# Inverse square roots by one Newton step and one third-order step, in a gated delta-net and expert-layer kernel

**Trace summary.** One profiled execution on the slowest core, in us unless ns is written; L12 is line 12 of the kernel. 1 busy time (PEld: TensorE's weight loads), 2 busy tenths in 40 slices (PEclk: granted clock), 3 DMA queues, 4 the chain that ended last, 5 costly groups with the idle time before them and its releaser, 6 DMA issues. The chain is left out here.

```text
span 2352.7 us, 50334 instructions
## 1 busy us (share of the span) xinstructions
PE 2130.1 (91%) x16226; PEld 1895.0 (81%) x16226; DVE 1773.0 (75%) x4277; ACT 1052.1 (45%) x2216; POOL 687.8 (29%) x1092
## 2 busy tenths in 40 slices
PE   4679999999999999999999998613799999999998
PEld 4468888888888888888888887512699999999887
DVE  6678888888888888888888887377577666666653
ACT  2334454444444544444445443202455555555542
POOL 0113232332332323323323232000434443344332
PEclk9789999999999999999999999856899999999999
DMA  5321212222222122121221221001444545454331
GB/s 190 114 35 37 57 36 48 44 37 53 39 41 53 36 48 44 37 54 39 43 52 36 48 42 26 8 7 56 153 157 165 188 150 168 143 176 166 125 120 19
DMA packets 307783, 181.71 MB, mean 77 GB/s; under 512 B 244716, under 2 KB 286064, under 8 KB 298512
## 3 DMA queue, kind: packets, MB, share of 16 engines
q1 hardware_dynamic: 255184, 149.21, 22.2%
q0 software_dynamic: 11280, 29.31, 4.4%
q10 hardware_dynamic: 41264, 2.51, 1.1%
HBM read 150.23 MB, written 32.51 MB: 78 GB/s over the span
## 5 line engine op out<-in xcount | busy, mean ns | idle before, releaser
L631 DVE TENSOR_TENSOR w_lo<-w_raw,w_hi 128x512 fp32r<-128x512 f32 x288 | 190.2, 688 | 3.9
L767 PE MATMUL ps_back<-w_hi,eh_hi 128*128 128x256 f32 x624 | 180.0, 289 | 3.2 <-DVE eh_lo L641 3.2
L767 PE MATMUL ps_back<-w_lo,eh_hi 128*128 128x256 f32 x624 | 176.5, 283 | 0.0
L767 PE MATMUL ps_back<-w_hi,eh_lo 128*128 128x256 f32 x624 | 176.4, 283 | 0.0
L721 ACT ACTIVATE w_hi<-w_raw 128x512 fp32r<-128x512 f32 x288 | 169.5, 626 | 0.0
L733 ACT ACTIVATE sact<-ps_inva 128x512 f32<-128x512 f32 (+1 forms) x96 | 49.7, 517 | 236.3 <-PE ps_inva L767 207.1
L1284 ACT ACTIVATE v_s<-ps_front 128x512 f32<-128x512 f32 x64 | 38.1, 595 | 237.9 <-PE ps_front L767 237.9
L1284 ACT ACTIVATE g_s<-ps_front 128x512 f32<-128x512 f32 x64 | 38.2, 598 | 225.8 <-PE ps_front L767 215.8
L1901 PE MATMUL ps_front<-kqT_t 128*128 128x256 f32 x512 | 129.2, 396 | 8.9 <-DVE aP L1585 8.9
L767 PE MATMUL ps_inva<-xT_hi,w_hi 128*128 128x512 f32 (+1 forms) x384 | 135.2, 352 | 1.7 <-DVE xT_lo L636 1.7
L1957 PE MATMUL ps_back<-state,kqT_t 128*128 128x128 f32 x1024 | 132.4, 279 | 3.2 <-DVE r_s L1657 1.7
(11 more groups left out here) (381 smaller groups left out, 6603.2 us busy)
## 6 DMA issues: line engine op xcount, KB each, us to landing
w_raw<-L_ffn_W_gate_dram SPq DMA_DIRECT2D x24, 1024.0 KB
w_raw<-L_ffn_W_up_dram SPq DMA_DIRECT2D x24, 1024.0 KB
w_raw<-L_ffn_W_down_dram SPq DMA_DIRECT2D x24, 1024.0 KB
dT<-alphaT_d SPq DMA_DIRECT2D x32, 512.0 KB, 3.7
x_all<-L_attn_x_dram SPq DMA_DIRECT2D x4, 1024.0 KB, 9.9
hTr<-hT_d SPq DMA_DIRECT2D x32, 128.0 KB, 3.7
lt_d<-aP SPq DMA_DIRECT2D x256, 8.0 KB, 1.5
xi<-low_d SPq DMA_DIRECT2D x32, 128.0 KB
```

The costliest lines, as they stand in the source:

```text
L631: V.tensor_tensor(piece(w_lo[p], m).bitcast(F32R), piece(w_raw, m), piece(w_hi[p], m), ALU.subtract).then_inc(split[n], 1)
L767: ins = MM(out_, w[a].bitcast(F32R), x[b].bitcast(F32R), start=start and n == 0, stop=stop and n == 2)
```

**Old kernel.**

- median of 3 runs: 2355.87 us (2354.88 to 2356.85)
- the profiled execution, its own time: 2354.47 us
- its span: 2352.7 us
- PE (TensorE) busy: 2130.1 us, 91%
- DVE (VectorE) busy: 1773.0 us, 75%
- ACT (ScalarE) busy: 1052.1 us, 45%
- POOL (GpSimd) busy: 687.8 us, 29%
- PE busy between 800 and 900 us: 99.16 us
- DVE busy between 800 and 900 us: 87.07 us

**Computes.**

```python
def gated_delta_net(h, ...):
    q = l2norm(silu(h @ Wq)); k = l2norm(silu(h @ Wk)); v = silu(h @ Wv)
    beta = sigmoid(h @ Wb); alpha = exp(-exp(A_log) * softplus(h @ Wa + dt_bias))
    def step(S, inp):                       # over the 512 tokens of a sequence
        S = S * a_t; kv = k_t @ S
        delta = (v_t - kv) * b_t
        S = S + outer(k_t, delta)
        return S, q_t @ S * DK ** -0.5
    return (rms_norm(o) * o_norm_w * silu(h @ Wg)) @ Wo
def _L0_attn_ref(x, ...):
    x = x + gated_delta_net(rms_norm(x), ...)
    return x + square(relu(rms_norm(x) @ W_fc)) @ W_proj
x = x + _L0_attn_ref(_layernorm(x), ...)
x = x + _L0_ffn_ref(_layernorm(x), ...)     # Sinkhorn routing, top 2 of 8 experts
```

**Patch.** VectorE's `root` in the loop and behind it becomes one Newton step and one step of third order, whose constants absorb the scale of a first step that is not normalized: ten linked instructions become eight. The two roots ahead of the loop keep the old form under a new name, `row_root`. GpSimd's `newton` gets the same shape: seven instructions become six, and its result carries the factor -256/3 that the next operation divides out. The counts that the semaphores wait for follow.

```diff
-NEWTON = -8192.0
+NEWTON = -256 / 3
...
-        N_NORM, N_ROW, N_M, N_O, N_LANE, N_PAIR, N_LATE = 13, 8, 6, 2, 13, 4, 33
+        N_NORM, N_ROW, N_M, N_O, N_LANE, N_PAIR, N_LATE = 11, 7, 5, 2, 13, 4, 27
...
             def newton(v, r, a, chain, n):
                 first_root(v, r, chain, n + 1)
-                c = 1.0
-                for k in range(3):
-                    m = n + 2 * k + 1
-                    link(pool.tensor_scalar(a, r, r, v, ALU.mult, ALU.mult), chain, m + 1)
-                    last = pool.tensor_scalar(r, a, -3.0 * c * c, r, ALU.add, ALU.mult)
-                    if k < 2:
-                        link(last, chain, m + 2)
-                    c *= -2.0 * c * c
-                assert c == NEWTON
-                return last
+                link(pool.tensor_scalar(a, r, r, v, ALU.mult, ALU.mult), chain, n + 2)
+                link(pool.tensor_scalar(r, a, -3.0, r, ALU.add, ALU.mult), chain, n + 3)
+                link(pool.tensor_scalar(a, r, r, v, ALU.mult, ALU.mult), chain, n + 4)
+                link(pool.tensor_scalar(a, a, -40 / 3, a, ALU.add, ALU.mult), chain, n + 5)
+                return pool.tensor_scalar(r, a, 80.0, r, ALU.add, ALU.mult)
...
             def root(ch, v, r, a):
                 ch.link(V.tensor_scalar(r.bitcast(I32), v.bitcast(I32), -0.5, ROOT_MAGIC, ALU.mult, ALU.add))
+                ch.link(V.scalar_tensor_tensor(a, r, -0.1875, r, ALU.mult, ALU.mult))
+                ch.link(V.tensor_tensor(a, a, v, ALU.mult))
+                ch.link(V.scalar_tensor_tensor(r, a, 0.5625, r, ALU.add, ALU.mult))
+                ch.link(V.scalar_tensor_tensor(a, r, 64 / 9, r, ALU.mult, ALU.mult))
+                ch.link(V.tensor_tensor(a, a, v, ALU.mult))
+                ch.link(V.scalar_tensor_tensor(a, a, -10 / 3, a, ALU.add, ALU.mult))
+                ch.link(V.scalar_tensor_tensor(r, a, 5.0, r, ALU.add, ALU.mult))
+
+            def row_root(ch, v, r, a):
+                ch.link(V.tensor_scalar(r.bitcast(I32), v.bitcast(I32), -0.5, ROOT_MAGIC, ALU.mult, ALU.add))
                 for _ in range(3):
                     ch.link(V.scalar_tensor_tensor(a, r, -0.5, r, ALU.mult, ALU.mult))
                     ch.link(V.tensor_tensor(a, a, v, ALU.mult))
                     ch.link(V.scalar_tensor_tensor(r, a, 1.5, r, ALU.add, ALU.mult))
...
-            root(ch, pv, pr, pa)
+            row_root(ch, pv, pr, pa)
...
-            root(ch, pms, pr2, pa)
+            row_root(ch, pms, pr2, pa)
```

More of the change, by code:

```diff
@@ L1187, in x_root @@
                 link(pool.tensor_scalar(xrow_v[:, 0:1], bag[:, 1:2], LN_EPS, None, ALU.add), x_pool, n)
-                link(newton(xrow_v[:, 0:1], xrow_r[:, 0:1], xrow_r[:, 1:2], x_pool, n), x_pool, n + 7)
+                link(newton(xrow_v[:, 0:1], xrow_r[:, 0:1], xrow_r[:, 1:2], x_pool, n), x_pool, n + 6)
                 pool.tensor_scalar(xrow_r[:, 0:1], xrow_r[:, 0:1], 1.0 / NEWTON, None, ALU.mult).then_inc(xr_ready, 1)
@@ L1211, in scaled_v @@
                     pool.wait_ge(front_evac[n], f_evac(f, FU_V + n))
-                pool.wait_ge(norm_dve, N_NORM * f + 12)
+                pool.wait_ge(norm_dve, N_NORM * f + 10)
                 pool.sem_inc(pool_turn, 1)
```

**After the run.** Run time went down by 0.76%.

| | before | after |
|---|---|---|
| median, first measurement | 2356.18 us (4 runs, 2354.88 to 2356.85) | 2338.22 us (4 runs, 2337.21 to 2341.96) |
| ratio | | 0.9924, 95% interval 0.9908 to 0.9939 |
| the profiled execution, its own time | 2354.47 us | 2339.08 us |
| its span | 2352.7 us | 2337.3 us |
| DVE busy | 1773.0 us | 1763.4 us |

The kernel is 0.8% faster in this measurement: 18 us.

A forecast was written before the change was run, and what follows sets the result against it. The prediction took TensorE as nearly full in the attention loop, meeting VectorE once per step. Gains of 6 + 3 + 1.3, about 10 us, were rounded down to 9, giving 2347 us, range 2341 to 2354.

The forecast's parts named there:

- Where VectorE meets TensorE: Attention loop: VectorE runs unbroken from the hid_lo subtraction; the root lies ahead of the o_s and delta product handovers.
- 0.21 us for each linked instruction: VectorE's root: two of ten linked instructions removed, each starting 0.21 us after the one before, so handovers come 0.42 us earlier.
- The handover of the delta products: Attention loop, where TensorE starts the second pair after L1585: 0.2 us won in each of 31 steps, 6 us.
- The handover of o_s: Attention loop, where TensorE transposes o_s after L1697: 3 us won of the 8.1 us idle in 13 steps.
- issue time between the two handovers: Attention loop: some of it will stay, so the sum of about 10 us was rounded down to 9.
- three roots, 1.3 us: Behind the loop: three roots stand alone on VectorE's path, 2 x 0.21 us each, 1.3 us won.
- a later wait, VectorE's for hid_hi, swallows GpSimd's gain: VectorE's stretch: it waits 23.2 us for a GpSimd root, but the later hid_hi wait, 43.7 us, should swallow that gain.
- The roots before the loop are unchanged: Ahead of the loop: the roots there do not change; no gain was counted.
- The way to end slower: Shifted VectorE stretch overlaps GpSimd's wide products differently, lengthening instructions ahead of the handover 0.4 us net per step: 2362 us; slower 0.04.

**Why the prediction was wrong in its size.**

The main cause of the gain: VectorE's stretch of work up to two handovers to TensorE set the loop's period, and two linked instructions less in it (each starts when a semaphore tells that the one before has ended) took 0.41 us from each step (42.76 to 42.35 us), some 13 us in 31 steps. With nothing but the root of the k and output norms changed, the kernel took 2344.40 us against 2357.27, 12.9 us less. The forecast was 2347 us in a range of 2341 to 2354; measured were 2338.22 us, outside that range, and in a second measurement beside its own runs of before 2342.04 us, inside it but 5 us below the forecast.

**Where VectorE meets TensorE: right.** The prediction had the root ahead of two handovers: TensorE transposes o_s, the scaled attention output, when VectorE has written it, and starts the second pair of delta products when VectorE has read the first pair out of PSUM. It had one stretch of VectorE running to both from hid_lo, the subtraction that waits for ScalarE's hid_hi. Two instructions more made the kernel 12.2 us slower (period 43.20 us), two fewer made it 12.9 us faster.

**0.21 us for each linked instruction: right.** The eight still start 0.20 to 0.22 us apart. By the section "Rules for kernel authors" of the page "VectorE: DVE Perf Modes" of the Trainium skill, a chain of VectorE instructions should be cut in the number of instructions, not of semaphores. The trace agrees for the number: an instruction that is 0.17 or 0.18 us long brings 0.21 us. No run here took the semaphores out.

**The handover of the delta products, 0.2 us in each of 31 steps: right in the number, in part by luck.** It gave 0.19 us. The prediction took the 0.20 us between the modelled end of the transposes and the start of the delta products for all that could be won there. Yet the delta products came 1.29 us behind the start of the transposes, and 0.93 us when a root of four instructions let them start unheld: 0.36 us could be won. It gave 0.19 us because the rest of VectorE's 0.42 us had been won at the transposes already.

**The handover of o_s, "3 us of the 8.1": this step failed.** It gave 0.22 us in each step (the transposes start 8.07 us behind the state products before and 7.85 us after, medians of 27 steps), 7 us in 31, where the prediction had 3. The 8.1 us had been read from a row over the whole span, of 13 waits of the transposing matmuls. One single wait behind the loop makes up most of it (TensorE from 1500 to 1512 us, before):

```profile
1501.60 1.97 PE L1991 MATMUL ps_back<-ident,o_s 128*128 128x128 f32 x8 [6.10 <-DVE o_s L1697]
```

In 27 steady steps the matmuls wait 1.7 us in all for o_s, in 11 of the steps. What the prediction put at nothing is the wait of the weight loads for the same transposes, 6.9 us in these 27 steps, 0.26 us in each, which the view of the waits gives as "issue" and no releaser. It was a wait for VectorE: with two instructions more it grew to 17.6 us in 26 steps, with two fewer it was gone. The prediction even rounded its sum down by 1 us for issue time between the two handovers; 0.17 us per step did stay there. By the weight-load rows TensorE waited 0.26 us per step for o_s and 0.44 us (12.0 us in 27 steps) for the reads of the delta products. That is 0.70 us, more than the 0.42 us that VectorE gives up, so all of these could be won: 31 x 0.42 = 13 us, where the prediction had 6 + 3 = 9.

**Behind the loop, "three roots, 1.3 us": too small.** Each of the three did get 0.4 us shorter. Left out were the last step's root, another 0.4 us, and GpSimd's roots there. The prediction's argument that a later wait, VectorE's for hid_hi, swallows GpSimd's gain holds in the loop: with GpSimd's roots alone the kernel kept its time (2356.04 against 2356.79 us). In the last step the wait for GpSimd's root of the norm ahead of the feed-forward part fell from 3.04 to 2.51 us, and that of 0.25 us for its root of the closing row norm went away; that these shorten the kernel there is argued, not shown by a run. With them the part outside the loop is 2.4 us, and the whole change 13 + 2.4 = 15.4 us, against 15.2 us in the second measurement. "The roots before the loop are unchanged" holds for two of three: the k root of the first tile became shorter too. Its 0.4 us cannot be seen, as that root starts 88.0 to 94.3 us into the eight profiled executions (88.1 before, 93.3 after the change), with the same instructions ahead of it.

**The first measurement's 18 us** are some 3 us more than that sum, and nothing here resolves these 3 us. By its interval the first measurement is a gain of 14 to 22 us, the second one of 12 to 19, and both hold 15.4. The two profiled executions of before and after differ by 15.4 us as well (2354.47 and 2339.08). The excess is not in the steady loop, whose period was 42.34 or 42.35 us in all four traces with the eight-instruction root. Outside it, TensorE works in pieces and its granted clock differs between executions. The last step in the kernel after, then with GpSimd's roots alone:

```profile
1442.50:1482.74 40.24, 31.95 (x280) 29.11 (x280) 17.46 (x54) 12.21 (x28) 6.81 (x18) 0.86 0.09 17
```

```profile
1456.17:1499.65 43.48, 35.53 (x280) 32.28 (x280) 18.04 (x57) 12.33 (x28) 6.81 (x18) 0.77 0.08 16
```

The same 280 matmuls are busy for 31.95 us at a mean granted clock of 0.86 and for 35.53 us at 0.77, and the step is 3.2 us longer, of which only 0.4 us is the root. The kernel before took from 2351.5 to 2361.7 us in its 24 runs beside the experiments. Whether the change itself moves the clock there in the mean stays open.

**The way to end slower,** a different overlap with GpSimd's wide products that lengthens VectorE's instructions, did not come: the o_s products take 2.19 us in both kernels. Of the two GpSimd products that it named, only that of v_s varies (1.90 to 2.48 us, in both kernels); that of k_s takes 1.90 us in each of its 32 runs.

**What followed the gain.** The change used up more than half of what was to be had there. With a root of four instructions instead of eight, 0.84 us less on VectorE, the period fell by only 0.29 us more, to 42.07 us, and who waits had turned: TensorE no longer waited for VectorE at the two handovers, and VectorE waited 1.00 us for the second delta products, where it had waited 0.44 us. The 0.41 and 0.29 us together are the 0.70 us of the weight-load rows of before.

**What to carry to other kernels.**

When one engine's unbroken stretch ends in a handover to a full engine, each link taken out was worth its start-to-start distance in every iteration, until the receiver's idle time was used up. Take that idle time from steady iterations only, and from the weight-load rows: here they gave 0.70 us per step at the two handovers, which is what two cuts of the root brought, while the matmul rows gave (1.7 + 5.6) / 27 = 0.27 us. Count an "issue" in front of a handover as a possible wait; adding a link on purpose shows whether it grows. An engine's own wait that stands ahead of a larger one in the same stretch was worth nothing in the loop; the last iteration, where the waits lie otherwise, has to be looked at by itself.

**What the runs showed of the hardware.**

- TensorE's idle time in the matmul rows understates what it can win here. The period fell by 0.41 us, and its modelled idle time fell by 0.35 us; with 0.09 us of modelled idle left per step, another 0.29 us could still be won. The page "Perfetto Trace Analysis" of the Trainium skill says in "Tensor Engine Instruction (MATMUL, LD_WEIGHTS)" that the end of a TensorE instruction is estimated rather than observed. The numbers agree with that: the transposes are listed with 1.09 us, but the delta products behind them start after 0.93 us when nothing holds them. And eight delta products were listed with 1.99 us when the first of them had waited for VectorE, and with 1.89 us when it had not; the difference stands in the first product's own row, 0.48 against 0.38 us.
- A linked GpSimd instruction of one column cost two to three times VectorE's here. In GpSimd's root of the norm ahead of the feed-forward part, after the change, they start 0.41 to 0.56 us apart, in VectorE's root of one column behind the loop 0.19 or 0.20 us; one less on GpSimd shortened VectorE's last wait for it from 3.04 to 2.51 us.

```profile
823.85 0.19 POOL L1158 TENSOR_SCALAR mrow_r<-mrow_v 128x1 int32<-128x1 int32 x1 [2.99 <-DVE mrow_v L1714]
824.26 0.34 POOL L1163 TENSOR_SCALAR mrow_r<-mrow_r,mrow_v 128x1 f32<-128x1 f32 x1 [0.22 <-POOL mrow_r L1158]
824.82 0.27 POOL L1164 TENSOR_SCALAR mrow_r<-mrow_r 128x1 f32<-128x1 f32 x1 [0.21 <-POOL mrow_r L1163]
```
